# A transformer block on one core: attention re-staged in rounds of four heads, with fp32 scores on row groups

## The chip, the cores and the metric

The kernel runs on one core of a Trainium2 chip. The metric is device time in microseconds (us) from launch to end. An execution under the profiler has a span of its own, from the first to the last instruction. Engines are named as in the profile: PE (matmul), PEld (its weight loads), DVE (vector), ACT (scalar), POOL, and SP, whose queue starts most DMAs.

## The reference, cut to what matters

A block with adaptive layer norms: attention, then a gated feed-forward with Hadamard transforms. Batch 4, 512 tokens, width 512, 16 heads of 32, all float32. The change lies in the attention alone:

```python
h = _layernorm(x, axis=-1) * (1 + ca) + sa
q = (h @ Wq + bq)   # k and v alike; split into 16 heads of 32
q = apply_rope(q); k = apply_rope(k)
attn = softmax(einsum('bhqd,bhkd->bhqk', q, k) / sqrt(32))
attn = attn * tril          # the causal mask comes after the softmax
o = einsum('bhqk,bhkd->bhqd', attn, v)
x = x + ga * (o @ Wo + bo)
```

The softmax runs over all 512 keys, so every score is needed; of the probabilities, the blocks above the diagonal are dropped.

## The kernel before

The program has three stages that follow each other on all engines: `stage_attention`, which ends with the attention's output in DRAM, `stage_project` (output projection, second layer norm, Hadamard), and `stage_ffn`. Only the first is touched.

In `stage_attention` a group g is four heads (4 x 32 = 128 partitions), and there are 4 batches x 4 groups = 16 groups m. Queries are taken in 4 tiles of 128 (index q). A unit u is one head and one query tile, 16 units to a group. The layer-normed x is turned (`norm_transposes`) and split into two float32r tiles, `ht_hi` and `ht_lo`. Each of q, k and v is then projected with three float32r products for each of four blocks, 12 matmuls of 128x512.

Rope (the rotation) takes a swap and a product with the sine on DVE, a product with the cosine and a sum on POOL. The rotated q and k are split on DVE into a high and a low part (`rope_hi`, `rope_lo`). SP copies these parts with 12 DMAs to a group (`send`) into `stack`, where three 32-row pieces stand on each other: one matmul of 96 rows then gives hi*hi + lo*hi + hi*lo of one head's scores in one float32r pass.

The order on every engine is written out unit by unit (`step`), in a loop over the first three batches (`on_loop`). At unit u PE issues the scores of unit u+2, the probability transposes of unit u-1 and a quarter of a projection (three matmuls), and at some units the sums. DVE finds the row maximum of unit u (`neg_max`); ACT takes the exponential with the row sum (`probs`) and copies the transposes of unit u-2 out of PSUM (`evac_probs`, one for each head and query tile, q+1 blocks wide). POOL masks the diagonal block. Scores have three PSUM banks, probability transposes two, other transposes one (`tr`). Projections of q and k run two groups ahead, of v one. `sums` multiplies the turned probabilities with v: four heads on the four 32-column groups of PE, in plain float32. The next batch's layer norm work falls into the second and third group of a batch. POOL also transforms W_down (`fly`, 16 pieces to a batch).

Of the kernel before, what the change touches and what calls it, by code (L numbers as in the profile page):

```python
# [20 lines left out]
F32 = mybir.dt.float32  # L21
# [5 lines left out]
P = 128  # L27
B = 4
# [108 lines left out]
def stage_attention(nc, a, sem, bank, t):  # L137
# [7 lines left out]
    with ctx:  # L145
        def sb(name, shape, dt=F32):
# [11 lines left out]
        ht_hi, ht_lo = t["pair_x"]  # L158
        qk_raw = sb("qk_raw", [P, 2, T])
        qk_swap = sb("qk_swap", [P, T])  # L160
        qk_rot = sb("qk_rot", [P, 2, T])
        qk_parts = sb("qk_parts", [P, 4, T], F32R)
        stack = sb("stack", [P, 2, 2, HG, T], F32R)
        v_wide = sb("v_wide", [P, T])
        v_sb = sb("v_sb", [P, 2, NT, P])
        probs = sb("probs", [P, 4, T])
# [11 lines left out]
        c_wide = sb("c_wide", [P, HS])  # L178
        mod_w = t["tile_b"]
        wdn = sb("wdn", [P, 2, INTER])  # L180

        mod_w01 = wdn[:].rearrange("p i (k n) -> p (i k) n", n=2 * H)

        s_bank, pt_bank, pr, tr, vo = bank[0:3], bank[3:5], bank[5], bank[6], bank[7]
        NPT, NPB = len(pt_bank), 4


        s_of = [u % 3 for u in range(U - 1)] + [1]
        s_back = [next(d for d in range(1, U) if s_of[(u - d) % U] == s_of[u]) for u in range(U)]
        S_FREE = max(s_back)  # L190

        names = ("w_loaded0 w_loaded1 w_loaded2 tables_loaded w_split_hi w_split_lo x_loaded stats_done aggr_done "
                 "vareps_done rstd_done normed pr_done pr_free tr_done tr_free ht_hi_done ht_split swapped "
                 "sin_done cos_done rotated qk_hi_done qk_split sc_done neg_max_done "
                 "exp_done masked pt_psum pt_done av_done vo_free inv_done wide_done attn_stored0 attn_stored1 "
                 "ot_loaded ot_hi_done ot_split wo_loaded wo_hi_done wo_split out_scale_loaded gate_chain gates_ready "
                 "gates_stored ident_loaded rows_loaded scale_rows_loaded mod_loaded had_loaded cols_psum cols_done silu_done c_zero "
                 "mod_psum mod_rows modc_psum modc_done bias_scaled scale_done c_copied mod_added "
# [3 lines left out]
        stacked = [[sem(f"b_stacked{slot}_{h}") for h in range(HG)] for slot in range(2)]  # L202
# [6 lines left out]
        last_b = B - 1  # L209
        x_by_batch = a["L0_attn_x"].rearrange("b (t p) h -> b p t h", p=P)  # L210

        wo_raw = (qk_raw, qk_rot)
        GB = slice(3 * HS, 3 * HS + B)
        gate, gate_size, out_scale = ht_f[:, 0, :], ht_f[:, 1, :], v_wide
        WO_AT, OT_AT, GATES_AT = 2, 6, 11
        wd_rows = a["L0_ffn_W_down"].rearrange("(k p) n -> k p n", p=P)
        mod_rows_by_block = a["L0_wmod"].rearrange("(k p) (i n) -> k p i n", p=P, n=H)[:, :, 2:6, :]
        SENT = 3 * 16


        V_AT, Q_AT, K_AT, PARTS = 0, 7, 11, 4
        V_TURN = U - 1
        TURN, EVAC = 1, 2
        SUMS = (11, 2)

        R_AT = 3
        OUT_AT = SUMS[1] + NT + 1
        LT_GROUP, LT_AT = G - 2, 4
        STATS_AT, NORM_AT = (4, 8, 9, 10), (14, 15, 16, 17)

        MOD_GROUP, MOD_COPY, MOD_AT = G - 1, 4, 8


        FLY_LEVELS, FLY_PIECES = 4, 4
        FLY_AT = range(2, 2 + 3 * FLY_LEVELS * FLY_PIECES, 3)
        ROTATE = OUT_AT + 1

        def on_loop(engine, step, tail):


            for u in range(ROTATE):
                step(0, 0, u, True, False)
            with engine.Fori(0, last_b) as b:
                for g in range(G):
                    for u in range(U):
                        if g or u >= ROTATE:
                            step(b, g, u, False, False)
                for u in range(ROTATE):
                    step(b + 1, 0, u, False, False)
            for g in range(G):  # L250
                for u in range(U):
                    if g or u >= ROTATE:
                        step(last_b, g, u, False, True)
            for u in range(ROTATE):
                tail(u)

# [5 lines left out]
        def tr_use(b, g, kind, last=False, kb=0):  # L262


            lt = 0 if last else KB
            off = {"r": 0 + (lt if g > LT_GROUP else 0), "lt": 1 + kb, "mod": 1 + lt,
                   "v": 1 + (lt if g >= LT_GROUP else 0) + (1 if g == MOD_GROUP else 0)}[kind]
            return b * (2 * G + KB + 1) + KB + 2 * g + off

        def v_turned(b, g, last=False):  # L270

            if g:
                return tr_use(b, g - 1, "v", last) + 2
            return tr_use(b, 0, "r") + 1

        TR_FINAL = tr_use(last_b, MOD_GROUP, "mod", True) + 1

        def sent(b, g):

            return (b * (G // 2) + g // 2 + 1) * SENT  # L280

        def stored_before(b, g):

            return (b * (G // 2) + (g - 1) // 2) * 16 + 1

        @block.sync
        def _(sp):
            sp.sem_inc(s["wd_stored"], 1)
            sp.sem_inc(s["attn_stored0"], 1)
            sp.sem_inc(s["attn_stored1"], 1)  # L290
# [9 lines left out]
            def send(m, slot, after_scores):  # L300

                sp.wait_ge(s["qk_split"], 2 * m + 4)
                if after_scores:

                    sp.wait_ge(s["sc_done"], (m - 1) * U + 1)
                for h in range(HG):
                    hs = slice(h * HS, (h + 1) * HS)

                    for r, parts in enumerate((slice(0, 3, 2), slice(0, 4, 3), slice(1, 3))):
# [3 lines left out]
            send(0, 0, False)  # L313

            def batch(b, last):
# [37 lines left out]
            with sp.Fori(0, last_b) as b:  # L353
                batch(b, False)
# [1298 lines left out]
```

## Time and profile before

| | us |
|---|---|
| median of 3 runs (lowest to highest) | 1148.33 (1147.23 to 1148.36) |
| the profiled execution's own time | 1146.15 |
| its span, first to last instruction | 1144.4 |
| first score matmul of the attention | at 51.50 |
| last attention output written by DVE | 473.20 + 0.69 |
| first matmul of the next stage | at 476.45 |

A start is in us from the span's start. A matmul's duration holds a modelled tail, so what an instruction costs its engine in a row of work is the distance from its start to the next start.

### The profile page before, as it was taken

Reading aid. Unit: us, or ns where it says so; the run is one execution under the profiler, and the core shown is the slowest. Engines: PE = TensorE matmul, PEld = TensorE weight load, DVE = VectorE, ACT = ScalarE, POOL = GpSimd, SP = SyncE. Lnnn points to the kernel's source line nnn. Section 1 sums busy time; section 2 is a strip of 40 time slices with the busy share of each in tenths; the row PEclk is TensorE's granted clock in tenths of the full one; section 3 lists DMA queues with packets and bytes.
Section 4 is the critical chain, followed back from the end, with each engine's and each line's share of the span. In section 5 each row is a group of like instructions: output and inputs, shape, how many; then the busy total and the mean of one; then the engine's idle time right before and its main releaser. Section 6 shows DMA issues by size and latency. Waiting matters only on the chain. (4 is left out here: it accounts for less than half of the span.)

```text
span 1144.4 us, 16660 instructions
## 1 busy us (share of the span) xinstructions
PE 1043.5 (91%) x5381; PEld 777.3 (68%) x5381; DVE 678.2 (59%) x1110; ACT 476.8 (42%) x1085; POOL 313.9 (27%) x421
## 2 busy tenths in 40 slices
PE   3788899899989987799589999999999999999997
PEld 1565566556656654576358888888888888888886
DVE  4478877887888767445634344344344344444588
ACT  2286887787778878365521111111111111111100
POOL 1336655665666564255330000000000000000000
PEclk8889999999999998799879999999999999999999
DMA  6242335244433445453141001000100101000042
GB/s 244 56 130 65 103 102 159 71 118 127 132 101 92 112 102 148 153 188 129 38 147 37 19 1 56 1 37 19 37 19 1 38 19 37 19 1 1 1 156 83
DMA packets 45004, 88.60 MB, mean 77 GB/s; under 512 B 4924, under 2 KB 9344, under 8 KB 43400
## 3 DMA queue, kind: packets, MB, share of 16 engines
q1 hardware_dynamic: 42120, 81.45, 23.6%
q10 hardware_dynamic: 2688, 6.29, 1.5%
q8 instruction: 34, 0.56, 0.2%
q14 instruction: 34, 0.28, 0.1%
q0 software_dynamic: 128, 0.03, 0.0%
HBM read 45.80 MB, written 16.79 MB: 55 GB/s over the span
## 5 line engine op out<-in xcount | busy, mean ns | idle before, releaser
L609 ACT ACTIVATE probs<-bank,neg_max 128x512 f32<-128x512 f32 x256 | 178.6, 698 | 78.5 <-DVE neg_max L795 66.0
L1554 DVE SCALAR_TENSOR_TENSOR act_f<-bank,ffn_scale,act_f 128x512 f32<-128x512 f32 x64 | 48.0, 751 | 227.6 <-PE bank L1481 227.6
L795 DVE TENSOR_REDUCE neg_max<-bank 128x1 f32<-128x512 f32 x256 | 170.6, 680 | 19.2 <-PE bank L398 18.3
L1532 ACT ACTIVATE act_f<-bank,ffn_scale 128x512 f32<-128x512 f32 x64 | 44.1, 689 | 324.3 <-PE bank L1481 324.3
L398 PE MATMUL bank<-stack 96*128 96x512 f32 x256 | 122.0, 477 | 29.7 <-ACT probs L609 22.6
L893 POOL TENSOR_SCALAR_AFFINE_SELECT probs_t<-probs_t 128x128 f32<-128x128 f32 x256 | 89.7, 352 | 170.4 <-ACT probs_t L587 169.3
L423 PE MATMUL bank<-ident,probs 128*128 128x128 f32 x640 | 118.0, 284 | 0.4 <-ACT probs_t L587 0.2
L587 ACT ACTIVATE probs_t<-bank 128x128 f32<-128x128 f32 (+3 forms) x256 | 113.6, 444 | 7.2 <-PE bank L423 7.0
L1573 DVE TENSOR_TENSOR acc<-bank,acc 128x512 f32<-128x512 f32 x112 | 77.2, 690 | 53.8 <-PE bank L1499 53.7
L1499 PE MATMUL bank<-wdn_hi,pair_x_hi 128*128 128x512 f32 x256 | 103.0, 402 | 2.2 <-DVE last_y L1598 2.2
L398 PEld LDWEIGHTS bank<-stack 96*128 96x128 f32 x256 | 49.6, 194 | 79.2 <-ACT probs L609 53.5
L423 PEld LDWEIGHTS bank<-ident,probs 128*128 128x128 f32 x640 | 84.1, 145 | 28.4 <-issue 5.7
L1481 PE MATMUL bank<-h_hi,wug_hi 128*128 128x512 f32 x256 | 101.2, 395 | 1.8 <-DVEq L1542 1.8
L1481 PE MATMUL bank<-h_hi,wug_lo 128*128 128x512 f32 x256 | 100.5, 393 | 0.0
L1481 PE MATMUL bank<-h_lo,wug_hi 128*128 128x512 f32 x256 | 100.2, 391 | 0.0
L1481 PE MATMUL bank<-h_hi,pair_w_hi 128*128 128x512 f32 x256 | 100.1, 391 | 0.0
L1499 PE MATMUL bank<-wdn_lo,pair_x_hi 128*128 128x512 f32 x256 | 100.1, 391 | 0.0
L1499 PE MATMUL bank<-wdn_hi,pair_x_lo 128*128 128x512 f32 x256 | 99.8, 390 | 0.0
L1481 PE MATMUL bank<-h_hi,pair_w_lo 128*128 128x512 f32 x256 | 99.7, 390 | 0.0
L1481 PE MATMUL bank<-h_lo,pair_w_hi 128*128 128x512 f32 x256 | 99.6, 389 | 0.0
L908 POOL TENSOR_TENSOR wdn<-wdn 128x512 f32<-128x512 f32 x64 | 85.7, 1340 | 0.0
L1499 PEld LDWEIGHTS bank<-wdn_hi,pair_x_hi 128*128 128x128 f32 x256 | 48.1, 188 | 13.6 <-DVE last_y L1598 3.8
(187 smaller groups left out, 1927.4 us busy)
## 6 DMA issues: line engine op xcount, KB each, us to landing
stack<-qk_parts SPq DMA_DIRECT2D x192, 128.0 KB, 2.4
wdn<-in_L_ffn_W_down SPq DMA_DIRECT2D x4, 1024.0 KB, 4.8
attn_d<-attn_out SPq DMA_DIRECT2D x16, 256.0 KB, 2.0
tile_b<-in_L_wmod SPq DMA_DIRECT2D x4, 1024.0 KB, 6.4
wd_d<-wdn SPq DMA_DIRECT2D x4, 1024.0 KB, 4.0
xs<-in_L_attn_x SPq DMA_DIRECT2D x4, 1024.0 KB, 6.7
x_d<-xs SPq DMA_DIRECT2D x16, 256.0 KB, 4.1
raw_dn<-wd_d SPq DMA_DIRECT2D x8, 512.0 KB, 3.2
```

What stands on the lines that cost most here:

```text
L398: nc.tensor.matmul(s_bank[s_of[u]][:], stack[0:3 * HS, slot, 0, h, q * P:(q + 1) * P], stack[0:3 * HS, slot, 1, h, :], start=True, stop=Tr ...
L423: ins = nc.tensor.transpose(pt_bank[u % NPT][:, j * P:(j + 1) * P], probs[:, u % NPB, j * P:(j + 1) * P], t["ident"][:])
L587: nc.scalar.activation(probs_t[q // 2][:, h, 0:q + 1, q % 2 * P:(q % 2 + 1) * P], pt_bank[u % NPT][:, 0:(q + 1) * P].rearrange("p (j n) -> ...
L609: nc.scalar.activation(probs[:, u % NPB, :], s_bank[s_of[u]][:], ACT.Exp, bias=neg_max[:, g % 2, u:u + 1], accum_out=row_sum[:, g % 2, u:u ...
L795: nc.vector.tensor_reduce(neg_max[:, g % 2, u:u + 1], s_bank[s_of[u]][:], AX.X, ALU.max, negate=True).then_inc(s["neg_max_done"], 1)
L893: nc.gpsimd.affine_select(out=v, in_=v, compare_op=ALU.is_ge, fill=0.0, base=0, pattern=[[1, P]], channel_multiplier=-1).then_inc(s["maske ...
L908: nc.gpsimd.tensor_tensor(w[:, ms, op, ns], v[:, ms, 0, ns], v[:, ms, 1, ns], (ALU.add, ALU.subtract)[op]).then_inc(s["butterfly"], 1)
L1481: ins = nc.tensor.matmul(bk[ib % 2][:], w[:, which, kb, ib * P:(ib + 1) * P], h[:, kb, b * T:(b + 1) * T], start=kb == 0 and n == 0, stop= ...
L1499: ins = nc.tensor.matmul(y_bank[tt % 2][:], x[:, half, ib, ts], w[:, ib, :], start=ib == 0 and n == 0, stop=ib == EB - 1 and n == 2)
L1532: nc.scalar.activation(act_f[:, ib % 2, :], g_bank[ib % 2][:], ACT.Silu, scale=fs[:, 1, e * EB + ib:e * EB + ib + 1]).then_inc(s["silu_don ...
L1554: nc.vector.scalar_tensor_tensor(out=f, in0=u_bank[ib % 2][:], scalar=fs[:, 0, e * EB + ib:e * EB + ib + 1], in1=f, op0=ALU.mult, op1=ALU. ...
L1573: nc.vector.tensor_tensor(acc[:, at, :], y_bank[tt % 2][:], acc[:, at, :], ALU.add).then_inc(s["acc_done"], 1)
```

## The change

The unit becomes a round: one query tile q of one group m, four heads together, 64 rounds in all, written out without a loop. Scores are plain float32 products of the rotated q and k, each head from its own 32 partitions, into four PSUM banks with one semaphore. `rope_hi`, `rope_lo`, `stack` and its DMAs go away. Projections run one group ahead, in blocks (`PROJECT`: 12 matmuls of q in round 0, 5 of k in round 1, 7 of k and 4 of v in round 2, 8 of v in round 3), and stand together with the sums ahead of the round's own first two transposes. All transposes share two banks in one order that PE and ACT follow (`turn_uses`). `ht` has a second pair of tiles. The layer norm of the next batch is spread over the rounds in `NORM_AT`. Every load on SP has a new place.

```diff
-            def send(m, slot, after_scores):
-
-                sp.wait_ge(s["qk_split"], 2 * m + 4)
...
-                        sp.dma_start(stack[r * HS:(r + 1) * HS, slot, :, h, :].bitcast(F32),
-                                     qk_parts[hs, parts, :].bitcast(F32)).then_inc(stacked[slot][h], 16)
...
+        s_bank, turn_bank, pr, vo = bank[0:HG], bank[HG:HG + 2], bank[6], bank[7]
...
+        PROJECT = ((("q", 0, 12),), (("k", 0, 5),), (("k", 5, 12), ("v", 0, 4)), (("v", 4, 12),))
+
+        NORM_AT = {(1, 0): 0, (1, 3): 1, (2, 0): 2, (2, 3): 3}
+        MOD_AT = (0, 3)
...
+        FLY_AT = {(0, 3): (0, 2), (1, 0): (2, 4), (1, 1): (4, 5), (1, 3): (5, 7), (2, 0): (7, 9), (2, 1): (9, 10),
+                  (2, 3): (10, 12), (3, 0): (12, 14), (3, 1): (14, 15), (3, 3): (15, 16)}
...
+            for m in range(M):
+                b, g = divmod(m, G)
+                if g == 0:
+                    if b:
+                        sp.wait_ge(s["wd_stored"], b * 16)
+                    sp.wait_ge(s["modc_done"], 2)
+                    sp.dma_start(wdn[:, 0, :], wd_rows[b]).then_inc(s["wd_loaded"], 16)
...
+                if g == G - 1:
+                    if b < B - 1:
+                        load_x(b + 2)
+                    sp.wait_ge(s["butterfly"], (b + 1) * FLIES)
+                    sp.dma_start(t["wd_d"][b], wdn[:, 0, :]).then_inc(s["wd_stored"], 16)
+                sp.wait_ge(s["vo_free"], m + 1)
+                sp.dma_start(t["attn_d"][b, g], attn_out[:, m % 2, :]).then_inc(s[f"attn_stored{m % 2}"], 16)
...
+            def turn_into(*use):
+
+
+                pe.wait_ge(s["turn_free"], TURN[use] + 1)
+                return turn_bank[TURN[use] % 2]
...
+            def scores(m, q):
+
+
+                if m or q:
+                    pe.wait_ge(s["exp_done"], m * U + q * HG)
+                if q == 0:
+                    pe.wait_ge(s["rotated"], 2 * m + 2)
                 for h in range(HG):
                     hs = slice(h * HS, (h + 1) * HS)
...
+                    ins = nc.tensor.matmul(s_bank[h][:], qk_rot[hs, m % 2, 0, q * P:(q + 1) * P], qk_rot[hs, m % 2, 1, :],
+                                           start=True, stop=True)
+                ins.then_inc(s["sc_done"], 1)
...
+            for kind in "qkv":
+                project(kind, 0, 0, 3 * KB)
+
+            for m in range(M):
+                b, g = divmod(m, G)
+                for q in range(NT):
+                    u0 = m * U + q * HG
+                    scores(m, q)
+                    if u0:
+                        probs_transposes(u0 - 2)
+                        probs_transposes(u0 - 1)
+                    if q == 1 and m:
+                        inv_transposes(m - 1)
+                    if q == 2:
+                        v_transposes(m)
+                    if b < B - 1 and (g, q) in NORM_AT:
+                        norm_transposes(b + 1, NORM_AT[g, q])
+                    if (g, q) == MOD_AT:
+                        mod_rows(b)
+                    if m + 1 < M:
+                        for kind, lo, hi in PROJECT[q]:
+                            project(kind, m + 1, lo, hi)
+                    if q == 1 and m:
+                        sums(m - 1, 1)
+                    if q == 3:
+                        sums(m, 0)
+                    probs_transposes(u0)
+                    probs_transposes(u0 + 1)
...
+            def exponent(uu):
+                m, u = divmod(uu, U)
+                act.wait_ge(s["neg_max_done"], uu + 1)
+                if uu >= HG:
+                    act.wait_ge(s["turned"], turned("probs", uu - HG))
...
+                    if u0:
+                        evac_probs(u0 - 4)
+                        evac_probs(u0 - 3)
+                    if q == 0 and m:
+                        evac_v(m)
+                    if m + 1 < M and q == 1:
+                        evac_qk(m + 1, 0)
+                    if u0:
+                        evac_probs(u0 - 2)
+                    exponent(u0)
+                    exponent(u0 + 1)
+                    if u0:
+                        evac_probs(u0 - 1)
+                    if q == 1 and m:
+                        evac_inv(m - 1)
+                    if q == 2:
+                        evac_turned_v(m)
+                    if b < B - 1 and (g, q) in NORM_AT:
+                        evac_norm(b + 1, NORM_AT[g, q])
+                    if (g, q) == MOD_AT:
+                        evac_mod(b)
+                    exponent(u0 + 2)
+                    if m + 1 < M and q == 2:
+                        evac_qk(m + 1, 1)
+                    exponent(u0 + 3)
...
-            def rope_hi(m, which, slot, copied):
...
-            def rope_lo(m, which):
...
+                    dve.wait_ge(s["sc_done"], m * NT + q + 1)
+                    for h in range(HG):
+                        u = q * HG + h
+                        nc.vector.tensor_reduce(neg_max[:, m % 2, u:u + 1], s_bank[h][:], AX.X, ALU.max,
+                                                negate=True).then_inc(s["neg_max_done"], 1)
+                    if q == 0 and m:
+                        inverse(m - 1)
+                    if q == 2 and m:
+                        normalize_output(m - 1)
+                    if m + 1 < M and q in (1, 2):
+                        rope_swap(m + 1, q - 1)
+                        rope_sin(m + 1, q - 1)
...
+                    if m + 1 < M and q in (2, 3):
+                        rope_add(m + 1, q - 2)
+                    if u0:
+                        mask(u0 - 2)
+                        mask(u0 - 1)
+                    if m + 1 < M and q in (1, 2):
+                        rope_cos(m + 1, q - 1)
...
+                    if (g, q) in FLY_AT:
+                        for i in range(*FLY_AT[g, q]):
+                            fly(b, i)
```

## Rows read from the trace of the kernel before

**Rows 1.** Windows by stage: stretch, length, busy and instructions by engine, PE clock, DMA

```profile
157.94:261.87 103.93, 94.31 (x617) 61.85 (x616) 83.96 (x140) 82.06 (x217) 64.40 (x98) 1.00 0.40 111
...
460.00:476.30 16.30, 10.08 (x77) 6.39 (x76) 8.32 (x14) 7.79 (x18) 6.19 (x10) 0.71 0.20 82
476.30:1144.40 668.10, 641.11 (x2892) 516.77 (x2892) 325.51 (x528) 133.78 (x205) 51.91 (x25) 0.98 0.15 51
```

**Rows 2.** Waits in 157.94 to 261.87: total us, times, longest

```profile
ACT probs L609 <- DVE neg_max L795: 16.5, 25, 1.7
PEld bank L398 <- ACT probs L609: 11.5, 18, 1.5
```

**Rows 3.** Instruction groups in 157.94 to 261.87: busy us, mean ns, idle before

```profile
L707 DVE TENSOR_TENSOR qk_parts<-qk_rot,qk_parts 128x512 fp32r<-128x512 f32 x8 | 7.6, 951 | 0.0
L703 DVE CAST qk_parts<-qk_rot 128x512 fp32r<-128x512 f32 x8 | 6.2, 773 | 8.5 <-POOL qk_rot L885 8.5
L587 ACT ACTIVATE probs_t<-bank 128x128 f32<-128x128 f32 x16 | 4.6, 290 | 0.0
```

**Rows 4.** Timeline of PE, two projection units: start, us, instruction

```profile
199.78 0.49 PE L423 MATMUL bank<-ident,probs 128*128 128x128 f32 x3
200.03 0.48 PE L372 MATMUL bank<-pair_x_hi,pair_w_hi 128*128 128x512 f32 x1
200.34 0.40 PE L372 MATMUL bank<-pair_x_lo,pair_w_hi 128*128 128x512 f32 x1
200.57 0.40 PE L372 MATMUL bank<-pair_x_hi,pair_w_lo 128*128 128x512 f32 x1
200.81 0.40 PE L398 MATMUL bank<-stack 96*128 96x512 f32 x1
```

**Rows 5.** Timeline, float32 products on four column groups, and their reader

```profile
129.66 0.86 PE L413 MATMUL bank<-probs_t,v_sb 128*32 128x256 f32 x16
...
148.23 1.07 PE L508 MATMUL bank<-tile_b,c_wide 128*32 128x512 f32 x8
149.22 0.50 PE L398 MATMUL bank<-stack 96*128 96x512 f32 x1
...
149.36 0.69 DVE L824 TENSOR_TENSOR mod_acc<-bank,mod_acc 128x512 f32<-128x512 f32 x1 [1.61 <-PE bank L508]
...
470.23 1.72 PE L413 MATMUL bank<-probs_t,v_sb 128*32 128x256 f32 x32 [1.53 <-POOL probs_t L893]
```

**Rows 6.** Timeline and line view of twelve transposes on three row groups

```profile
481.64 0.43 PE L1156 MATMUL bank<-ident,mod_acc 4*128 4x4 f32 x12
...
L1156 PE MATMUL bank<-ident,mod_acc x12: 197/198/220, 481.6 to 481.9; 4*128 4x4 f32 x12
```

**Rows 7.** Timeline of all engines, one turn from exponential to exponential

```profile
133.82 0.69 ACT L609 ACTIVATE probs<-bank,neg_max 128x512 f32<-128x512 f32 x1
...
134.48 0.60 ACT L587 ACTIVATE probs_t<-bank 128x512 f32<-128x512 f32 x1
134.65 0.50 PE L398 MATMUL bank<-stack 96*128 96x512 f32 x1
...
134.95 0.70 ACT L564 ACTIVATE qk_raw<-bank,cols 128x512 f32<-128x512 f32 x1
134.96 0.68 DVE L795 TENSOR_REDUCE neg_max<-bank 128x1 f32<-128x512 f32 x1
...
135.68 0.69 ACT L609 ACTIVATE probs<-bank,neg_max 128x512 f32<-128x512 f32 x1
```

**Rows 8.** Timeline of ACT and PE ahead of the first scores

```profile
42.51 0.69 ACT L569 ACTIVATE v_wide<-bank,cols 128x512 f32<-128x512 f32 x1 [3.45 <-PE bank L372]
...
51.50 0.47 PE L398 MATMUL bank<-stack 96*128 96x512 f32 x1 [0.88 <-DMA stack<-qk_parts]
```

**Rows 9.** Timeline, the end of the attention

```profile
466.67 0.68 ACT L609 ACTIVATE probs<-bank,neg_max 128x512 f32<-128x512 f32 x1
...
473.20 0.69 DVE L724 TENSOR_TENSOR attn_out<-bank,inv_t 128x512 f32<-128x512 f32 x1 [4.90 <-ACT inv_t L580]
```

More of the change, by code:

```diff
@@ L221, in stage_attention @@
[L221 to L231, printed above, removed]
-        FLY_LEVELS, FLY_PIECES = 4, 4
[L235 to L255, printed above, removed]
+        M = B * G
@@ L260, in pr_use @@
             return 3 * m + "qkv".index(kind)
[L262 to L274, printed above, removed]
@@ L353, in _, with load_mod, load_x @@
-            with sp.Fori(0, last_b) as b:
-                batch(b, False)
-            batch(last_b, True)
+            def load_mod(b):
+                sp.dma_start(mod_w[:], mod_rows_by_block[b]).then_inc(s["mod_loaded"], 16)
+            def load_x(b):
+                sp.wait_ge(s["turned"], turned("norm", b - 1, KB - 1))
+                if b < B:
+                    sp.dma_start(xt[:], x_by_batch[b]).then_inc(s["x_loaded"], 16)
+                else:
+                    sp.wait_ge(s["attn_stored0"], 16 * G // 2)
+                    sp.wait_ge(s["attn_stored1"], 16 * G // 2)
+                    sp.dma_start(xt[:], t["attn_d"][0].rearrange("g p t -> p g t")).then_inc(s["ot_loaded"], 16)
@@ L401, in sums, with mod_rows @@
-            def sums(m, slot, pair, js):
-                if js[0] == 0:
-                    if pair == 0:
-                        pe.wait_ge(s["vo_free"], m + 1)
-                    pe.wait_ge(s["masked"], m * U + 2 * (pair + 1) * HG)
-                end = 2 * pair + 1
-                for j in js:
+                ins.then_inc(s["turned"], 1)
+            def mod_rows(b):
+                pe.wait_ge(s["mod_loaded"], (b + 1) * 16)
+                out = turn_into("mod", b)
+                for n in range(4):
+                    ins = nc.tensor.matmul(out[n * HS:(n + 1) * HS, :], silu_c[:, b, :], mod_w[:, n, :],
+                                           start=True, stop=True)
+                ins.then_inc(s["turned"], 1)
@@ L410, in sums @@
+            def sums(m, pair):
+                end = 2 * pair + 1
+                if pair == 0 and m:
+                    pe.wait_ge(s["vo_free"], m)
+                pe.wait_ge(s["turn_free"], turned("v", m) + 2)
+                pe.wait_ge(s["masked"], m * U + 2 * (pair + 1) * HG)
+                for j in range(end + 1):
                     skip = P if j == end else 0
@@ L515, in tail @@
[L515 to L526 removed]
+            norm_transposes(0, 2)
+            norm_transposes(0, 3)
@@ L578, in evac_inv, with evac_norm @@
-            def evac_inv(at):
-                act.wait_ge(s["tr_done"], at + 1)
-                nc.scalar.activation(inv_t[:], tr[:], ACT.Copy).then_inc(s["tr_free"], 1)
-            def evac_probs(m, uu, u):
+            def evac_norm(b, kb):
+                waits = [(s["turned"], turned("norm", b, kb))]
+                if b * KB + kb >= 2:
+                    waits.append((s["ht_split"], b * KB + kb - 1))
+                if b and kb == 1:
+                    waits.append((s["mod_added"], b + 1))
+                wait_apart(act, s["act_passed"], *waits)
+                nc.scalar.activation(ht_f[:, kb % 2, :], turn_bank[TURN["norm", b, kb] % 2][:], ACT.Identity,
+                                     bias=t["modc"][:, 0, kb, b:b + 1],
+                                     scale=t["modc"][:, 1, kb, b:b + 1]).then_inc(s["turn_free"], 1)
@@ L647, in _ @@
+            for h in range(HG):
+                evac_probs(M * U - HG + h)
+            evac_inv(M - 1)
         @block.vector
         def _(dve):
-            dve.sem_inc(s["vo_free"], 1)
-            dve.sem_inc(s["ht_split"], 2)
-            dve.sem_inc(s["qk_split"], 2)
             def split_lo(w):
@@ L865, in _ @@
+            inverse(M - 1)
+            normalize_output(M - 1)
         @block.gpsimd
```

676 lines of the change are left out of this document (260 added, 416 removed).

## Prediction, made before the changed kernel was run

> **What bounds the kernel now.** I read the windows first, cut at the first scores, at one batch and at the stage's end. From 476.30 on the clock and the work belong to stages that the change leaves alone: 668.1 us [rows 1]. So all that can move is the 476 us before. In there a batch of four groups takes 103.93 us, and no engine is full: PE 94.3, DVE 84.0, ACT 82.1 [rows 1]. The waits say what fills the rest: ACT's exponentials wait for the row maximum, and PE's score loads wait for exponentials to free a bank [rows 2]. This is a loop through three engines, score to maximum to exponential to the next score, with three banks of slack. DVE is the late one in it, and the groups of its instructions show why: rope's two splits cost 13.8 us of a batch, and 8.5 us stand idle ahead of one of them until POOL has added [rows 3]. In the timeline I then took the price of each PE item, in a dense stretch.
>
> **PE, item by item.** A projection matmul costs 0.23 us (200.34 to 200.57), 0.31 as the first behind transposes; three transposes take 0.25 us and leave 0.08 on the matmul behind them, 0.11 each [rows 4]. The old score costs about 0.33 with the transposes behind it, 16 to a group. Sums of a first pair take 0.86 less a tail of 0.08, of a second pair 1.72 less 0.08 [rows 5]. The tail is that of the modulation rows, listed with 1.07 but followed by the next matmul after 0.99 [rows 5]. Getting in and out of these costs 0.1 each.
>
> The new scores have no row of their own form. Their neighbours: the modulation rows are float32, 512 columns wide, four at once on the four column groups, 0.99 us for all [rows 5]. That row groups also run side by side is shown by twelve small transposes whose operands begin at partitions 0, 32 and 64: each takes 0.2 us, and all twelve 0.43 [rows 6]. I take 1.1 us for a block of four heads, switch included. Bounds: 0.85 below (0.99 less an entry and a tail); above, four heads one behind the other, 4 x 0.9 = 3.6 us.
>
> The Trainium skill, "TensorE: Matmul & The Clock Gate", section "Measured speedup vs the span model", gives 3.07 times for four row tiles, not four times. By that page a block is 4 x 0.9 / 3.07 = 1.17 us, an estimate, and the 64 blocks come to 4 us more than in my sum. Rows 6 agree that row groups overlap; that factor no row here shows.
>
> PE in the four rounds of a group, with 0.11 for a transpose and 0.08 for entering a projection block:
> - q=0: scores 1.1, 8 transposes 0.88, 12 projection matmuls 2.86, 2 transposes 0.22: 5.06
> - q=1: 1.1, 2 transposes 0.22, 4 for the sums' inverse 0.44, 5 matmuls 1.25, sums 1.75, 4 transposes 0.44: 5.20
> - q=2: 1.1, 0.44, v's four 0.44, 11 matmuls 2.70, 0.66: 5.34
> - q=3: 1.1, 0.66, 8 matmuls 1.94, sums 0.89, 0.88: 5.47
>
> That is 21.1 us for a group.
>
> **The chain through one round.** The new wait is that of `scores`: all four exponentials of the round before. Behind it on PE stands everything, transposes and projections too, so PE does its own work first and then meets the chain. Its links are in one turn of the timeline: exponential at 133.82 to the score it frees at 134.65, 0.83; maximum at 134.96 to exponential at 135.68, 0.72 [rows 7]. From the start of a four-tile float32 block to its reader on DVE it is 148.23 to 149.36, 1.13 [rows 5]. So from the last exponential of a round to the first of the next 2.68 us pass, whatever else happens. Then ACT goes on: an exponential costs 0.66, a 512-wide copy of transposes 0.47 (134.48 to 134.95) [rows 7]; a 128-wide one, 0.29 listed [rows 3], costs 0.15 without its tail, and I put 0.26 and 0.37 between. Evacuations of q, k and v take 0.57, those of turned tiles 0.48 (estimates from the same two rows).
> - q=0: `evac_probs(u0 - 2)` stands ahead of the first exponential and needs transposes that follow the scores: 0.83 + 1.1, three more starts at 0.11, 0.3 from the last one's start to its copy (a transpose is listed with 0.27, [rows 4]: 0.49 less two starts), and 0.47 for the copy are 3.03; then 0.66 + 0.66 + 0.47 + 0.66: 5.5
> - q=1: 2.68 + 1.32 + 0.15 + 0.48 + 0.66 = 5.3; but PE starts 0.83 late, waits 0.3 for a turn bank, until ACT has copied out `u0 - 2`, and needs 5.20, which ends 5.5 behind the same mark: 5.5
> - q=2: 2.68 + 1.32 + 0.26 + 0.48 + 0.66 + 0.57 (k's evacuation): 6.0
> - q=3: 5.2 on ACT, 5.47 on PE: 5.5
>
> A group: 22.5 us. PE is busy for 94% of it, so I expect the clock to stay at 2.4 GHz (granted 1.00 at 91% [rows 1]). Within a batch the layer norm adds 0.57 twice (where ACT leads) and 0.65 twice (where PE does), the modulation rows 1.4: 3.8. A batch: 4 x 22.5 + 3.8 = 93.8, against 103.93.
>
> **What costs nothing, and its cover.** DVE loses the splits and keeps four maxima of at most 0.68 in a round; behind them lie 2.9 to 3.3 us for an inverse, an output, a swap and sine, or a norm step. The tightest is q=2, where the swap of k waits for the evacuation that ACT ends the round with; its sine then runs beside POOL's cosine and can delay the maxima of q=3 by some 0.3 us, which that round's PE work covers. If not, 16 x 0.3 = 5 us. SP loses 192 issues. Its loads now stand behind `vo_free`, which comes in q=2 of the group after: the next x is issued at the end of that round and read in q=3 by DVE, so DVE may stand there for a us or two, twice, just before its maxima are due. W_down's load has the same delay and POOL's butterflies as its only readers.
>
> **Both ends of the stage.** Before, v of group 0 has left PE at 42.51, but the first score waits until 51.50, for a DMA of `stack` and behind two more projections [rows 8]. Now scores follow v at once. The first norm transposes have two banks and q's projection starts block by block, some 2.5 us saved: scores at 40. At the end, from the last exponential to the last output 473.89 - 466.67 = 7.2 us [rows 9]; now the inverse's transposes stand ahead of the sums: 6. The last group has no projections; its end had a granted clock of 0.71 [rows 1], so its scores partly run at 1.2 GHz: 4 us more for the group, and 2.4 less as the last batch has no norm step.
>
> **The sum.** Last exponential at 40 - 0.83 + 4 x 93.8 - 2.4 + 4 = 416, last output at 422, against 473.9: 52 us less. The profiled execution's 1146.15 becomes 1094. It stands 2.2 us under the median of the runs; for a median I say 1096.
>
> **Rivals.**
> - Four heads do not run side by side on PE. For it: no row shows four row groups at full width, each writing 128 partitions of its own bank. Against: rows 6. With 3.6 us for 1.1 a round's PE work is about 7.8 and the chain 2.5 longer; 64 x 2.4 is 154 us more: 1250, slower. It decides from a block of about 1.9 us on, where 64 x 0.8 eats the 52 us. 6%.
> - The chain is longer than its links: one wait more per round, for a maximum that rope delays, a turn bank, or a cooler clock. For it: DVE is already slowed where POOL works, as a split of 128x512 takes 0.95 us on the mean [rows 3], while a maximum of that size takes 0.68 [rows 7]. At 0.5 us in each round 64 x 0.5 = 32: 1128. 20%.
> - PE alone sets the pace, since the waits fall into each other: 4 x 21.1 + 2.9 = 87.3 a batch: 26 us less, 1070. 14%.
> - The splits and DMAs were hidden anyway and only the start is won: 1146 - 11 = 1135. Against it: the waits of rows 2 go through DVE. 4%.
> - The forecast: 56%.
>
> Bounds: below, PE's pace with blocks of 0.85, 1096 - 26 - 4 = 1066; above, the longer chain with 5 us for q=2's delay, 1133, and some of the fourth rival. Range 1066 to 1138. A measurement of this kernel tells 0.2% from no change. Faster is all but the first rival and its neighbours: 0.91, same 0.02, slower 0.07.
>
> **What would show it.** Blocks of eight score records within 1.0 to 1.2 us and four maxima behind each; starts of rounds 5.5 to 6 us apart; PE over 90% busy at a clock of 1.00 in the middle batches; a batch of 94 us; the first score near 40. It is wrong if score records of different heads stand behind each other, if PE waits for exponentials over 1 us in most rounds, or if the clock falls within a batch.

## The result, and the profile after

The changed kernel takes 1129.65 us (median of 4 runs, 1128.58 to 1132.59), the kernel before 1147.78 beside it (1146.18 to 1148.36): a ratio of 0.985, 95% interval 0.983 to 0.986. The change wins 18 us where 52 were forecast. The profiled span is 1126.9 us.

The windows of the changed kernel, cut at the first scores, at one batch and around the end of the attention (columns as in [rows 1]):

```profile
0.00:41.09 41.09, 20.99 (x78) 12.18 (x78) 21.99 (x40) 12.43 (x13) 11.03 (x13) 0.92 0.66 247
...
143.71:245.97 102.26, 91.61 (x682) 58.27 (x681) 79.43 (x122) 81.79 (x218) 63.06 (x98) 1.00 0.18 63
...
444.50:461.07 16.57, 10.77 (x82) 6.42 (x83) 6.50 (x11) 9.16 (x22) 3.68 (x9) 0.75 0.22 88
461.07:1126.90 665.83, 638.58 (x2892) 515.01 (x2892) 325.46 (x528) 133.68 (x205) 51.92 (x25) 0.98 0.15 51
```

Against [rows 1]: a batch takes 102.3 us instead of 103.93, not the 93.8 of the forecast; the clock stays at 1.00 as forecast, and PE is busy for 90% of a batch. So such a batch gives back only 1.7 us. The larger part of the win, 10.4 us, stands at the start: the first scores at 41.09 instead of 51.50. From the first scores to the last output the attention takes 417.5 us instead of 422.4.

The new score line in the list of instruction groups, four of its records in the view of that line from 251.53 to 252.06, and a few rows of the timeline at four places: the first scores, the second and third round of group 8, the first two rounds of group 14, and the end. A score row with x4 is a block that the end of the queried window cuts; a whole block has x8.

```profile
L379 PE MATMUL bank<-qk_rot 32*128 32x512 f32 x512 | 75.2, 658 | 8.2 <-ACT probs L543 7.5
```

```profile
L379 PE MATMUL bank<-qk_rot x4: 692/692/692, 251.5 to 251.6; 32*128 32x512 f32 x4
```

```profile
41.09 1.14 PE L379 MATMUL bank<-qk_rot 32*128 32x512 f32 x8
42.16 0.50 PE L330 MATMUL bank<-pair_x_hi,pair_w_hi 128*128 128x512 f32 x1
...
251.55 1.14 PE L379 MATMUL bank<-qk_rot 32*128 32x512 f32 x8 [0.43 <-ACT probs L543]
252.62 0.44 PE L403 MATMUL bank<-ident,probs 128*128 128x128 f32 x2
253.41 0.63 PE L358 MATMUL bank<-ident,inv_wide 128*128 128x128 f32 x4 [0.35 <-ACT probs_t L534]
...
256.76 0.66 PE L403 MATMUL bank<-ident,probs 128*128 128x128 f32 x4
257.35 0.71 PE L379 MATMUL bank<-qk_rot 32*128 32x512 f32 x4
...
259.43 0.63 PE L351 MATMUL bank<-ident,v_wide 128*128 128x128 f32 x4 [0.35 <-ACT probs_t L534]
...
261.26 0.39 PE L330 MATMUL bank<-pair_x_hi,wk_lo 128*128 128x512 f32 x1
261.37 0.70 ACT L543 ACTIVATE probs<-bank,neg_max 128x512 f32<-128x512 f32 x1
...
262.03 0.71 ACT L503 ACTIVATE qk_raw<-bank,cols 128x512 f32<-128x512 f32 x1
...
262.80 0.50 PE L330 MATMUL bank<-pair_x_hi,wv_hi 128*128 128x512 f32 x1 [1.14 <-ACT qk_raw L503]
...
264.57 1.14 PE L379 MATMUL bank<-qk_rot 32*128 32x512 f32 x8
...
403.32 1.75 DVE L676 SCALAR_TENSOR_TENSOR ht_f<-mod_acc 4x512 f32<-4x512 f32 x1
...
404.05 1.14 PE L379 MATMUL bank<-qk_rot 32*128 32x512 f32 x8 [0.39 <-ACT probs L543]
405.11 1.38 DVE L679 TENSOR_SCALAR ht_f<-ht_f 4x512 f32<-4x512 f32 x1
...
407.96 1.29 DVE L734 TENSOR_REDUCE neg_max<-bank 128x1 f32<-128x512 f32 x2
...
444.56 2.09 PE L379 MATMUL bank<-qk_rot 32*128 32x512 f32 x8 [0.22 <-ACT probs L543]
...
457.86 0.69 DVE L664 TENSOR_TENSOR attn_out<-bank,inv_t 128x512 f32<-128x512 f32 x1 [4.04 <-PE bank L394]
```

A block of four heads is eight records, two for each head, 1.14 us from the first start to the last end; PE starts its next work after 1.07. The cut block at 257.35 shows how: its first four records, each listed with 0.69 us, span only 0.71 from the first start to the last end, so they start within about 0.02 us of each other. Overlapping records alone would not tell four row groups from one (projection matmuls are listed with 0.40 too, and follow each other at 0.23); but those start one after the other and these four at once, and e7 below, which takes the heads in turn, settles it.

The third round shows where the batch lost its gain. k's last product starts at 261.26. ScalarE is then in its third exponential, and only behind it copies k out of the bank (262.03). v's first product goes into the same bank and starts at 262.80: 1.54 us from start to start where 0.23 would do. PE is recorded busy for 5.73 of the round's 7.22 us; the rest is this wait of 1.14 and one of 0.35 for a turn bank. The view of waits puts this on record for the batch 143.71 to 245.97 (total us, times, longest):

```profile
DVE neg_max L734 <- PE bank L379: 13.7, 13, 2.3
...
PEld bank L330 <- ACT qk_raw L503: 6.9, 4, 2.2
...
PE bank L330 <- ACT qk_raw L503: 5.1, 4, 1.8
...
PE bank L358 <- ACT probs_t L534: 1.4, 4, 0.3
PE bank L351 <- ACT probs_t L534: 1.4, 4, 0.3
PE bank L344 <- ACT probs_t L534: 1.4, 4, 0.3
```

Four times a batch, once in each group, the matmuls of L330 stand still for k's copy; and three kinds of transposes (of the inverse, of v, of the norm) wait 0.35 us each for a turn bank. DVE, the late engine of before, now waits itself, for scores.

Rounds are measured from the start of one score block to the start of the next, in the timeline. In a group without layer norm work (group 3; group 11 for the last row) they are, in us:

| | q=0 | q=1 | q=2 | q=3 | group |
|---|---|---|---|---|---|
| forecast | 5.5 | 5.5 | 6.0 | 5.5 | 22.5 |
| after | 5.58 | 5.82 | 7.22 | 5.56 | 24.18 |
| e1_v_late | 5.58 | 5.81 | 6.11 | 6.49 | 23.99 |
| e2_k_copy_later | 5.58 | 5.82 | 7.90 | 5.56 | 24.85 |
| e3_v_four_less | 5.58 | 5.82 | 6.12 | 5.55 | 23.06 |
| e4_whole_blocks | 5.58 | 5.65 | 6.26 | 5.32 | 22.80 |
| e8_two_ahead | 5.58 | 5.43 | 5.79 | 5.33 | 22.13 |
| e7_heads_in_turn | 10.19 | 10.61 | 12.90 | 10.66 | 44.36 |
| e9_transposes_first | 7.42 | 7.34 | 8.35 | 7.22 | 30.34 |

### The profile page after: what moved, and what is told of

Its sections match the earlier page's. It is cut to its first block and busy times, and to the rows that moved or that the text cites. A ratio compares the mean times of both kernels' runs of the same rounds, so it can differ in the third digit from the quotient of the medians.

```text
span 1126.9 us, 15518 instructions
## 1 busy us (share of the span) xinstructions
PE 1023.4 (91%) x5637; PEld 755.6 (67%) x5637; DVE 654.2 (58%) x1042; ACT 474.6 (42%) x1089; POOL 309.0 (27%) x421
## 5 line engine op out<-in xcount | busy, mean ns | idle before, releaser
L734 DVE TENSOR_REDUCE neg_max<-bank 128x1 f32<-128x512 f32 x256 | 158.9, 682 | 68.0 <-PE bank L379 68.0
L543 ACT ACTIVATE probs<-bank,neg_max 128x512 f32<-128x512 f32 x256 | 175.6, 698 | 13.8 <-DVE neg_max L734 13.7
L534 ACT ACTIVATE probs_t<-bank 128x128 f32<-128x128 f32 (+3 forms) x256 | 105.7, 442 | 72.4 <-PE bank L403 72.3
L808 POOL TENSOR_SCALAR_AFFINE_SELECT probs_t<-probs_t 128x128 f32<-128x128 f32 x256 | 82.2, 331 | 145.0 <-ACT probs_t L534 143.7
L403 PEld LDWEIGHTS bank<-ident,probs 128*128 128x128 f32 x640 | 72.2, 144 | 69.2 <-issue 55.5
L403 PE MATMUL bank<-ident,probs 128*128 128x128 f32 x640 | 99.7, 287 | 7.3 <-ACT probs_t L534 6.2
L823 POOL TENSOR_TENSOR wdn<-wdn 128x512 f32<-128x512 f32 x64 | 89.1, 1406 | 0.3
L379 PE MATMUL bank<-qk_rot 32*128 32x512 f32 x512 | 75.2, 658 | 8.2 <-ACT probs L543 7.5
L1389 PEld LDWEIGHTS bank<-h_hi,wug_hi 128*128 128x128 f32 x256 | 48.5, 189 | 12.1 <-DVEq L1450 2.2
```

What stands on the lines that cost most here:

```text
L379: ins = nc.tensor.matmul(s_bank[h][:], qk_rot[hs, m % 2, 0, q * P:(q + 1) * P], qk_rot[hs, m % 2, 1, :], start=True, stop=True)
L403: ins = nc.tensor.transpose(out[:, j * P:(j + 1) * P], probs[:, uu % HG, j * P:(j + 1) * P], t["ident"][:])
L534: nc.scalar.activation(probs_t[q // 2][:, h, 0:q + 1, q % 2 * P:(q % 2 + 1) * P], turn_bank[TURN["probs", uu] % 2][:, 0:(q + 1) * P].rearr ...
L543: nc.scalar.activation(probs[:, u % HG, :], s_bank[u % HG][:], ACT.Exp, bias=neg_max[:, m % 2, u:u + 1], accum_out=row_sum[:, m % 2, u:u + ...
L734: nc.vector.tensor_reduce(neg_max[:, m % 2, u:u + 1], s_bank[h][:], AX.X, ALU.max, negate=True).then_inc(s["neg_max_done"], 1)
L808: nc.gpsimd.affine_select(out=v, in_=v, compare_op=ALU.is_ge, fill=0.0, base=0, pattern=[[1, P]], channel_multiplier=-1).then_inc(s["maske ...
```

## The experiments

Theory A: the missing time is a wait of PE in the third round. Products of k and of v share the one projection bank, and in that round the bank changes hands while ScalarE is busy with exponentials. Rival: the loop from score over maximum and exponential is simply longer than its links, so that PE's wait lies beside it and is worth nothing. The first four experiments take this apart, the next two follow what was left, and the last two undo one half of the change each, to price the halves.

**e1_v_late.** v's first four products move to the fourth round, so no bank changes hands within a round.

```diff
-        PROJECT = ((("q", 0, 12),), (("k", 0, 5),), (("k", 5, 12), ("v", 0, 4)), (("v", 4, 12),))
+        PROJECT = ((("q", 0, 12),), (("k", 0, 5),), (("k", 5, 12),), (("v", 0, 12),))
```

> Theory A (PE waits in q=2 for ACT to copy k out of the one projection bank): with all 12 matmuls of v in q=3 nothing of q=2 needs that bank any more. Rounds q=2 fall from 7.22 us to about 6.1, where ACT's chain holds them; rounds q=3 grow from 5.56 to about 6.5 by four matmuls of 0.23. Time about 1126 us (1122 to 1130). Theory B (q=2 is long because its chain through PE, DVE and ACT is longer than I summed): q=2 stays near 7.2 and q=3 still grows by 0.9: about 1143 us.

Measured: 1127.11 us (1125.99 to 1129.7), ratio to before 0.982 (0.980 to 0.985). The timeline of a third round and the start of the fourth:

```profile
259.75 0.40 PE L330 MATMUL bank<-pair_x_hi,wk_lo 128*128 128x512 f32 x1
260.51 0.71 ACT L503 ACTIVATE qk_raw<-bank,cols 128x512 f32<-128x512 f32 x1
...
261.95 1.14 PE L379 MATMUL bank<-qk_rot 32*128 32x512 f32 x8 [1.14 <-ACT probs L543]
```

The third round falls from 7.22 to 6.11, close to the forecast's 6.0, and now ends at the wait that the forecast had for it, that for the fourth exponential (1.14 us). The fourth round takes over v's products and grows by 0.93, which is four matmuls at 0.23. As Theory A has it: in those 1.14 us of idle time four products of 0.23 would find room, so the 1.1 us are the wait's; but moving the products costs the fourth round nearly as much again. The ranges of e1 and of the changed kernel overlap, so here the timeline decides, not the medians.

**e2_k_copy_later.** k's copy moves behind the fourth exponential.

```diff
                     exponent(u0 + 2)
+                    exponent(u0 + 3)
                     if m + 1 < M and q == 2:
                         evac_qk(m + 1, 1)
-                    exponent(u0 + 3)
```

> k's copy moved behind the last exponential of q=2, so that ACT's chain to that exponential is 0.57 us shorter and the bank is free 0.66 us later. Theory A: rounds q=2 grow from 7.22 to about 7.9, time about 1139 us. Theory B: they shrink by up to 0.57, time about 1121 us, or stay.

Measured: 1149.91 us (1144.88 to 1152.09), ratio 1.001 (0.999 to 1.003): the whole win is gone. Third rounds take 7.90 us, as Theory A has it, in groups where the clock holds (8.6 in groups 1 and 5, whose third round is 0.7 longer in the changed kernel too). In the eight groups where it falls they take up to 9.6 (group 13), in the first group 10.2, and the round behind is longer too. The windows of a third round where the clock holds (group 3), and of a group where it falls (group 4), first two rounds, third, fourth:

```profile
134.47:142.37 7.90, 5.78 (x35) 3.75 (x34) 4.70 (x8) 5.28 (x15) 4.71 (x7) 1.00 0.31 86
147.92:159.31 11.39, 10.65 (x86) 6.73 (x85) 9.38 (x20) 9.84 (x28) 4.52 (x11) 1.00 0.23 94
159.31:168.14 8.83, 6.71 (x34) 4.35 (x33) 4.78 (x9) 5.56 (x15) 3.63 (x6) 0.89 0.40 137
168.14:175.97 7.83, 7.49 (x55) 4.05 (x55) 5.94 (x8) 4.86 (x13) 5.24 (x7) 0.91 0.39 150
```

PE is idle for 2.1 us in both third rounds; in group 4 the granted clock is 0.89 in this round and 0.91 in the next. So the expectation had the direction and the size of the wait, but not the clock, and the time came out 11 us above the 1139 expected.

**e3_v_four_less.** v's first four products are left out for groups 1 to 15, so neither the wait nor their work is there (v is incomplete in this kernel).

```diff
-(("k", 5, 12), ("v", 0, 4)), (("v", 4, 12),))
+(("k", 5, 12),), (("v", 4, 12),))
...
-                if lo == 0 and m:
+                first = 4 if kind == "v" and m else 0
+                if lo == first and m:
```

> The first 4 of 12 products of v are left out for groups 1 to 15 (v is the sum of the other 8), so that no projection follows k's in q=2, and q=3 keeps its eight. Theory A: q=2 falls to about 6.1, q=3 stays at 5.56, time about 1112 us. Theory C (PE simply has too much work in q=2): at most the four matmuls' 0.93 us come back in each group, 6.3 and about 1116 us. Theory B: q=2 stays at 7.2, time about 1129 us.

Measured: 1113.71 us (1112.75 to 1117.39), ratio 0.971 (0.968 to 0.974). The third round is 6.12 as in e1, and the fourth stays at 5.55: the wait and the four products together are worth 16 us. The round gives back 1.10 us, more than the 0.93 that Theory C allowed, and PE stands for 1.15 us at its end, waiting for the fourth exponential: too much work on PE was not the cause.

**e4_whole_blocks.** The bank changes hands between rounds alone: q in the first, k whole in the second, v in the third and fourth. The copies of q and k stand early in the round behind. The second sums move from the second to the third round, the output's product on DVE to the fourth, the load of the next x on SP one group earlier.

```diff
-        PROJECT = ((("q", 0, 12),), (("k", 0, 5),), (("k", 5, 12), ("v", 0, 4)), (("v", 4, 12),))
+        PROJECT = ((("q", 0, 12),), (("k", 0, 12),), (("v", 0, 5),), (("v", 5, 12),))
...
-                    if q == 1 and m:
+                    if q == 2 and m:
                         sums(m - 1, 1)
...
-                    if m + 1 < M and q == 1:
-                        evac_qk(m + 1, 0)
+                    if m + 1 < M and q in (1, 2):
+                        evac_qk(m + 1, q - 1)
...
```

> Each projection ends with a round: q in q=0, k whole in q=1, v in q=2 (5) and q=3 (7); the copies of q and k stand early in the round after; the second sums move from q=1 to q=2, the output's normalisation to the start of q=3, x's load one group earlier. The work is the same. Theory A: rounds of 5.6, 5.4, 5.7 and 5.6 us, a group 22.3 instead of 24.17, time about 1100 us (1096 to 1108). Theory B, or that the wait of a round's scores for all four exponentials sets the pace: groups stay above 23.5 us, time 1119 us or more.

Measured: 1108.3 us (1106.57 to 1109.28), ratio 0.966 (0.964 to 0.968), just above the range that Theory A gave and far below Theory B's 1119. The group falls to 22.8, and the third round stands 0.56 above what was expected. Its PE timeline says why:

```profile
320.21 1.14 PE L379 MATMUL bank<-qk_rot 32*128 32x512 f32 x8
321.28 0.66 PE L403 MATMUL bank<-ident,probs 128*128 128x128 f32 x4
322.28 0.63 PE L351 MATMUL bank<-ident,v_wide 128*128 128x128 f32 x4 [0.35 <-ACT probs_t L534]
322.67 0.48 PE L330 MATMUL bank<-ht_odd_hi,wv_hi 128*128 128x512 f32 x1
...
325.67 0.87 PE L403 MATMUL bank<-ident,probs 128*128 128x128 f32 x6
326.47 0.71 PE L379 MATMUL bank<-qk_rot 32*128 32x512 f32 x4
```

This round no longer ends in a wait for an exponential; it is PE's own work and one wait of 0.35 us for a turn bank. Several things moved together in e4; which of them gives which part of the gain was not taken apart.

**e5_whole_blocks_gates.** e4, with the five gate operations of DVE, which stood together in the first round of group 14, split: three go to the last round of group 13, two to the last round of group 14.

```diff
-                    if not ahead and (g, q) == (2, 0):
-                        gates()
+                    if not ahead and (g, q) in ((1, 3), (2, 3)):
+                        gates(g - 1)
...
```

> Takes the whole-block order (span 1104.8 us) and splits the five gate operations of VectorE, which all stood in the first round of group 14, over the last rounds of groups 13 and 14. In the changed kernel the maxima of the second round of group 14 waited 2.8 us behind them (scores ready at 405.2, maxima at 407.96) and that round and the next took 8.13 and 8.32 us. Theory A (VectorE's queue in that one round is late, the rest of the order is not touched): rounds of group 14 fall to at most 7 us each, the last output comes about 3 us earlier, span about 1102, median about 1105. Rival (the long rounds there come from the falling clock at the end, not from the gates): no change, 1108.

Measured: 1105.95 us (1104.4 to 1107.13), ratio 0.965 (0.962 to 0.968). Group 14 takes 5.58, 5.65, 6.26 and 5.33; in e4 its second round took 8.12. That is 2.5 us less, as Theory A has it, and the rival (only the clock) is out. The attention, first scores to last output, falls from 395.0 to 392.1 us. That this meets the 3 us of the expectation is in part luck: the first group also falls by 1.3, as its last block took 2.09 us at a low clock in the profile of e4 and 1.14 here, and what follows group 14 grows by 0.7. The ranges of the runs overlap, so the timeline decides here, not the medians.

**e8_two_ahead.** e5, with two products of the round's projection placed ahead of the transposes that wait for a turn bank.

```diff
+                    ahead = PROJECT[q] if m + 1 < M else ()
+                    if ahead:
+                        kind, lo, hi = ahead[0]
+                        project(kind, m + 1, lo, lo + 2)
+                        ahead = ((kind, lo + 2, hi), *ahead[1:])
                     if q == 1 and m:
                         inv_transposes(m - 1)
...
```

> The whole-block order with the split gates, and two products of the round's projection placed on TensorE ahead of the transposes of the inverse, of v and of the norm, which each waited about 0.35 us for ScalarE to empty the shared bank of the transposes. Theory A (TensorE sets the pace of the second and third round, so a wait of its own that gets covered is time won): second and third round about 0.27 us shorter each, rounds with norm transposes too; about 0.5 us a group and 0.3 to 0.5 in four rounds a batch, together about 8 us less than the order without it, about 1097. Rival (the chain over VectorE and ScalarE sets the pace of these rounds, TensorE's wait lies beside it): no change, about 1105.

Measured: 1098.02 us (1097.03 to 1098.98), ratio 0.958 (0.955 to 0.960), the fastest version here. PE's timeline in the same round, and the window of one batch:

```profile
315.68 0.66 PE L403 MATMUL bank<-ident,probs 128*128 128x128 f32 x4
316.09 0.48 PE L330 MATMUL bank<-ht_odd_hi,wv_hi 128*128 128x512 f32 x1
316.41 0.40 PE L330 MATMUL bank<-ht_odd_lo,wv_hi 128*128 128x512 f32 x1
316.69 0.63 PE L351 MATMUL bank<-ident,v_wide 128*128 128x128 f32 x4
```

```profile
138.60:232.16 93.56, 89.53 (x681) 57.18 (x680) 79.41 (x122) 80.88 (x218) 62.83 (x98) 1.00 0.19 69
```

v's transposes follow without a wait; the second round falls by 0.22, the third by 0.47. Of the rounds with norm transposes only the last ones of groups fall, by 0.35; the first ones stay at 6.25, and the second round of a batch's third group grows from 5.74 to 5.99. So the expected total was met, but not in every round where it was expected. A batch takes 93.6 us, PE is busy for 96% of it.

**e7_heads_in_turn.** The changed kernel, but each head's scores wait for those of the head before.

```diff
                 for h in range(HG):
+                    if h:
+                        pe.wait_ge(s["sc_head"], 3 * (m * NT + q) + h)
                     ins = nc.tensor.matmul(s_bank[h][:], ...)
-                ins.then_inc(s["sc_done"], 1)
+                    ins.then_inc(s["sc_head" if h < HG - 1 else "sc_done"], 1)
```

> The changed kernel with each head's scores made to wait until the scores of the head before it are complete, so that the four row groups are used one after the other. It puts a price on the rival that the heads don't run side by side, which the prediction put at 3.6 us a block and 154 us in all. In the changed kernel a block takes 1.14 us from the first start to the last end. Theory A (the four row groups do run at once, and that is where the short block comes from): the block takes four separate times, each of about 1.05 to 1.15 us with its own release, 4.2 to 4.6 us, the rounds get about 3.3 us longer, 64 rounds, about 210 us: 1340. Rival (the short block comes from something else, so that the order of the heads is worth little): block below 2 us, at most 60 us more: under 1190.

Measured: 1471.37 us (1463.05 and 1479.69), ratio 1.283 (1.274 to 1.293). From the PE timeline one head by itself (x2) and rows of one round, and that round's window:

```profile
427.40 1.12 PE L381 MATMUL bank<-qk_rot 32*128 32x512 f32 x2
...
463.32 5.56 PE L381 MATMUL bank<-qk_rot 32*128 32x512 f32 x8
...
472.45 0.63 PE L330 MATMUL bank<-pair_x_hi,pair_w_lo 128*128 128x512 f32 x1
472.87 0.63 PE L330 MATMUL bank<-pair_x_hi,pair_w_hi 128*128 128x512 f32 x1
...
475.69 4.66 PE L381 MATMUL bank<-qk_rot 32*128 32x512 f32 x8
```

```profile
463.32:475.68 12.36, 12.18 (x35) 6.90 (x34) 5.55 (x8) 5.76 (x14) 3.85 (x6) 0.72 0.00 0
```

A block takes 4.66 us, releases between the heads included, up to 5.95 where the clock is low, and 8.45 twice in the last group. One head's two records take 1.12 us, almost as much as four heads together in the changed kernel. 4.66 is just above what Theory A expected; so the short block does come from four row groups at once. The kernel is 130 us slower than expected on top, and PE's other work slows down too: in the projection behind a block of 5.56 us, matmuls first follow each other at 0.43 us (472.45 to 472.87, 1.2 GHz) and later, from 474.00 on, at 0.23.

**e9_transposes_first.** The changed kernel with the round's own first two probability transposes back ahead of its projections and sums.

```diff
+                    probs_transposes(u0)
+                    probs_transposes(u0 + 1)
                     if m + 1 < M:
...
                     if q == 3:
                         sums(m, 0)
-                    probs_transposes(u0)
-                    probs_transposes(u0 + 1)
```

> The changed kernel with the other half of the change undone: the round's own first two probability transposes stand ahead of the projections and sums on TensorE, not behind them. Theory A (TensorE waits at these transposes for the second exponential, which ends about 4.2 us after the scores' start, and only then does the 2.9 to 3.1 us of projections and sums): a plain first round 7.4 us instead of 5.58, the second and the fourth about as long, the third about 7.5 instead of 7.22, a group about 29.5 us instead of 24.2, 16 groups about 80 us more: 1210; more still if the idle time lets TensorE's clock fall. Rival (the chain over VectorE and ScalarE hides TensorE's order): no more than 10 us longer, 1140.

Measured: 1218.9 us (1218.16 and 1219.63), ratio 1.063 (1.059 to 1.067). PE in a first round:

```profile
393.42 0.33 PE L403 MATMUL bank<-ident,probs 128*128 128x128 f32 x1 [0.92 <-ACT probs L543]
394.67 0.30 PE L403 MATMUL bank<-ident,probs 128*128 128x128 f32 x1 [0.92 <-ACT probs_t L534]
394.80 0.47 PE L330 MATMUL bank<-ht_odd_hi,pair_w_hi 128*128 128x512 f32 x1
...
397.76 1.14 PE L379 MATMUL bank<-qk_rot 32*128 32x512 f32 x8
```

PE stands twice for 0.92 us, first for an exponential and then for the copy that frees a turn bank, and the projection's 3 us follow instead of filling these gaps. The third round takes 8.35 us where 7.5 was expected, and in a few first rounds (groups 0, 2, 7, 8, 10) the granted clock falls to 0.78 to 0.82. With the rounds alone, without PE's order, the new attention would be slower than the old one.

## Why the prediction was wrong, point by point

**Direction and range held, the forecast time did not:** 1129.65 where 1096 was forecast. Span against span, the forecast was 1094 less the 1.75 us around it, 1092.25; measured 1126.9, 34.7 us more. They stand in the trace in four places. Differences of rounds are taken from the table; 12 is the number of groups in three batches.

**The three full batches, 25.7 us.** From the first scores to the fourth batch 348.14 - 41.09 = 307.05 us passed, forecast 3 x 93.8 = 281.4.
- The step that failed is the third round's 6.0 us. It counted k's copy once, as 0.57 us of ScalarE's time, and then had PE do "its own work first". It missed that v's products wait for that copy inside the same round, in `project`'s `pr_free`, with the third exponential ahead of it on ScalarE. 7.22 - 6.0 = 1.22 us, 12 times: 14.6. That this is a wait and no work, e1 shows (6.11 without it), and e2 that it grows with the copy's place on ScalarE.
- In the second round, 5.82 for 5.5: 12 x 0.32 = 3.8. The turn bank's wait was in the sum, with 0.3, and is 0.35. Mis-sized is PE's work, 5.45 (5.80 less the wait) for 5.20: two transposes ahead of a wait hold PE for 0.44 (252.62, and the wait of 0.35 ends at 253.41), not 0.22, and the last four take 0.59 (256.76 to 257.35), not 0.44. e8, which covers the wait, gets 5.43 for the round. The first and fourth round, at 5.58 and 5.56, add 12 x 0.14 = 1.7.
- The batch's extras: 102.2 (the third batch) - 4 x 24.17 = 5.5 instead of 3.8, 3 x 1.7 = 5.2. Layer norm's two kinds of rounds cost 0.67 and 0.94 for 0.57 and 0.65, the modulation rows 1.6 for 1.4, and the step of DVE that adds them (1753 ns, named in no term) delays the maxima of a third round by 0.7.
- These are 25.3 of the 25.7; the other 0.4 is the first group, 26.18 us where the same group of the later batches takes 25.78.

**The last batch, 9.8 us:** 458.55 - 348.14 = 110.4, forecast 422 - 40 - 281.4 = 100.6. Groups 12 and 13 lose 1.9 (25.8, less 22.5 and the 1.4 of the modulation rows) and 2.05 (24.55) as above. Group 14 takes 27.6 for 22.5: five gate operations on DVE hold up the maxima of scores that were ready at about 405.2 until 407.96, and the block that follows takes 2.09 us, at a granted clock of 0.82 in its round. The prediction did not price the gates; e5 shows the 2.5 us that their place costs in the order of e4. The rest, 0.8, lies in the last group.

**The start, 1.1 us:** first scores at 41.09, forecast 40. **The next stages, 2.3 us less:** 665.83 for 668.1. 25.7 + 9.8 + 1.1 - 2.3 = 34.3 of the 34.7.

**What held.** The block: PE is held for 1.07 us against 1.1, and from the first start to the last end it is 1.14. The first and fourth rounds within 0.1 us. The clock at 1.00 inside the batches. The covers that were named held, but for the delays of the maxima just listed.

**Held by luck, or read wrongly.** The estimate from the Trainium skill, "TensorE: Matmul & The Clock Gate", section "Measured speedup vs the span model", was 1.17, near the 1.14; but its factor does not agree with this case. e7's head by itself takes 1.12 us by its records, so four tiles side by side give 4 x 1.12 / 1.14 = 3.9 times, not 3.07, and the 0.9 for a head, which no row of the kernel before shows, made up for it. (64 times 0.07 would also be 4.5 us, not 4.) The twelve small transposes of [rows 6] do not show that row groups overlap: in [rows 4] the records of full-height matmuls overlap too, listed with 0.40 and 0.23 apart. And the links add up to 5.0 on ACT for the fourth round, not 5.2, which changes nothing, as PE's 5.47 leads there.

**The rivals.** "The chain is longer" gave 1128 and came out nearest in time. It named the turn bank and late maxima, which are there, but 0.5 us in every round is not what happened: the largest share is one wait of 1.2 us in one round of four, and on PE, not in the chain. "PE alone sets the pace" is what e8 comes near to: PE 96% busy, but 93.6 us a batch and not 87.3. Its work is 89.5 us, 2.2 more than that sum, and 4.0 are waits: among others the first round still ends in 0.40 us for an exponential, the second in 0.18. That e8's batch agrees with the forecast's 93.8 is no support for the forecast's working: it is another order of work, with a third round of 5.79 that PE sets, not 6.0 that ScalarE sets. "Only the start is won" (1135) was closer than it deserved: the first 10 us of the win are the start's. And "heads do not run side by side" looks priced too low: e7's rounds grow by 4.6 to 5.7 us in group 3, not 2.4. But e7 also holds the releases between the heads and runs at a granted clock of 0.74 to 0.84 there, so it does not price that rival by itself.

**Two parts of the change** (each undone alone): row groups at once are worth 1471 - 1130 = 341 us against heads in turn, releases and clock included; PE's order 1219 - 1130 = 89.

Still open: why e2's clock falls in some groups and holds in others with the same wait; no run here separates them.

## What to carry to other kernels

When work is moved in one piece on an engine, list each wait inside the moved piece, not only those at its edges: a PSUM bank that changed hands in the middle of a round cost here what stood in the queue of the engine that empties it (1.14 us in the changed kernel, 1.77 with one exponential more ahead, in e2). Let a shared bank change hands at a boundary where the emptying copy stands first in its queue, and put independent products ahead of a transpose that must wait for a bank. Then look for once-only work (gates, statistics) ahead of the short instruction on which the whole loop waits.

## What was not expected of the hardware

- The granted clock can be low while PE is recorded busy: with heads in turn, PE is recorded busy for 12.18 of 12.36 us and the granted clock is 0.72. Before the projection matmuls at the 1.2 GHz spacing stand a block of 5.56 us, in which one row group at a time works, and transposes. That the block is the cause is not shown.
- PE's idle time in a round does not tell by itself whether the clock falls. e2's third round in group 4 has 2.1 us of it, a granted clock of 0.89 and a score block of 1.8 us for 1.14 behind it; in group 3 the same 2.1 us stand beside 1.00. In the changed kernel the clock stayed at 1.00 through three batches, with 1.45 to 2.2 us idle in each third round and 3.4 in the first group's.
- A DVE addition of 128x512 with one input in PSUM takes 0.69 us [rows 5]; `add_mod`, with both inputs in SBUF, took 1.75, and so did a gate operation on 4 partitions. During both, POOL was at work on `wdn` (1.72 us from 181.27, 3.11 from 403.09); two later gate operations, without that work beside them, took 0.69. So POOL's work is the likely partner, but no run takes it away.
